# Another opening for an attention kernel with a per-batch bias: order of transfers and of the first tiles

## What was changed

The table of the bias and the stage numbers become one array, brought by one transfer at the head of SyncE's queue; before, ScalarE issued two. GpSimd copies the first 256 columns of it onto 12 of 128 cleared rows, and TensorE makes from them the bias of tiles 0 and 1 alone, which VectorE reads from PSUM; that of tiles 2 and 3 comes by a transfer. The first keys come behind the first queries, their high part is made on VectorE, and all low parts of keys are made there (two were GpSimd's). The keys of batch 1 (k_sb, half 1) were issued ahead of the values of batch 0 and of all moves; now they are issued behind the moves of tile 0, a 256 KB piece of queries and the bias of batch 1. TensorE does the scores of tiles 0 to 3, then the values of tile 0, the scores of tile 4, the values of tile 1. The lists of ScalarE, VectorE and GpSimd are put in another order. The loop is the same.

```diff
--- before.py
+++ after.py
...
 
-POOL_K = (0, 2)
+FIRST_K = 1
 
 OPENING = 6
 OPENING_SP = 5
-OPENING_PE = 5
-
-
-def attention(nc, x_p, x_t, x_first, f_p, f_t, f_first, stage, embed, embed_rows, out):
+OPENING_PE = 3
+
+
...
@@ -251,35 +249,39 @@
             def load_first_queries(j):
                 sp.dma_start(q_sb[:, 0, j, :, :], x_first[j, :, :, :]).then_inc(first_q_loaded[j], 16)
 
+            sp.dma_start(small_sb[:, :], small).then_inc(small_loaded, 16)
+            load_first_queries(0)
             load_first_keys(0)
-            load_first_queries(0)
             load_first_keys(1)
             load_first_keys(2)
             load_first_queries(1)
             load_first_keys(3)
+
+            sp.wait_ge(stage_ready, 1)
+            row0 = sp.value_load(stage_row[0:1, 0:1], min_val=0, max_val=2 * STAGES - 1)
+            row1 = sp.value_load(stage_row[0:1, 1:2], min_val=0, max_val=2 * STAGES - 1)
+            sp.dma_start(bias[:, 0, FIRST_Q:, :], embed_rows[bass.ds(row0, 1), :, FIRST_Q * P:]).then_inc(bias_loaded[0], 16)
             load_first_queries(2)
             load_first_queries(3)
+            load(sp, v_sb[:, 0, :, :], f_p, 0, 0, v_loaded[0])
+            sp.wait_ge(exp_done, 1)
+            move_probabilities(0, 0)
+
+            sp.dma_start(q_sb[:, 1, 0, :, :], x_t[1, :, 0, :, :]).then_inc(second_q_loaded, 16)
+            sp.dma_start(bias[:, 1, :, :], embed_rows[bass.ds(row1, 1), :, :]).then_inc(bias_loaded[1], 16)
             load(sp, k_sb[:, 1, :, :], f_t, 1, 0, k_loaded[1])
-
-            sp.dma_start(q_sb[:, 1, 0, :, :], x_t[1, :, 0, :, :]).then_inc(second_q_loaded, 16)
-            sp.wait_ge(stage_ready, 1)
-            load_bias(0, 1)
-            load(sp, v_sb[:, 0, :, :], f_p, 0, 0, v_loaded[0])
+            sp.wait_ge(exp_done, 2)
+            move_probabilities(0, 1)
             sp.dma_start(q_sb[:, 1, 1:, :, :].rearrange("p j n s -> p j (n s)"), x_t_rows[1, :, 1:, :]
                          ).then_inc(q_loaded[1], 16)
-            sp.wait_ge(exp_done, 1)
-            move_probabilities(0, 0)
-            sp.wait_ge(exp_done, 2)
-            move_probabilities(0, 1)
-            load(sp, x_sb[:, 0, :, :], x_p, 0, 0, x_loaded[0])
             sp.wait_ge(exp_done, 3)
             move_probabilities(0, 2)
-            load(sp, v_sb[:, 1, :, :], f_p, 1, 0, v_loaded[1])
+            load(sp, x_sb[:, 0, :, :], x_p, 0, 0, x_loaded[0])
             sp.wait_ge(exp_done, 4)
             move_probabilities(0, 3)
-
-            sp.wait_ge(pool_klo_done, len(POOL_K))
-            sp.wait_ge(klo_done, C - len(POOL_K))
+            load(sp, v_sb[:, 1, :, :], f_p, 1, 0, v_loaded[1])
+
+            sp.wait_ge(klo_done, C)
             load(sp, k_sb[:, 0, :, :], f_t, 2, 0, k_loaded[0])
             sp.wait_ge(qlo_done, C)
             load(sp, q_sb[:, 0, :, :, :].rearrange("p j n s -> p j (n s)"), x_t_rows, 2, 0, q_loaded[0])
...
@@ -302,6 +304,12 @@
         def _(pool):
             pool.iota(own_i[:, :], pattern=[[0, 1]], base=-STAGES, channel_multiplier=1).then_inc(own_ready, 1)
             pool.memset(idle_sb[:, :], 0.0).then_inc(idle_ready, 1)
+
+            pool.wait_ge(embed_cleared, 1)
+            pool.wait_ge(small_loaded, 16)
+            pool.tensor_copy(embed_sb[:2 * STAGES, :, :],
+                             small_sb[:, :FIRST_Q * P].bitcast(F32).rearrange("p (j s) -> p j s", s=P)
+                             ).then_inc(embed_ready, 1)
 
             def add_bias(m, c):
 
@@ -335,20 +343,18 @@
                 low_values(m, c + LEAD_V_LO)
                 add_bias(m, c + LEAD_BIAS)
 
-            def low_first_keys(n):
-                pool.wait_ge(khi_done, n + 1)
-                pool.tensor_tensor(k_lo[:, 0, n, :], k_sb[:, 0, n, :], k_hi[:, 0, n, :].bitcast(F32), ALU.subtract
-                                   ).then_inc(pool_klo_done, 1)
-
-            for n in POOL_K:
-                low_first_keys(n)
+
+            pool.wait_ge(qlo_done, FIRST_Q)
             add_bias(0, 2)
             add_bias(0, 3)
+            low_values(0, 0)
+            low_values(0, 1)
+            low_values(0, 2)
             add_bias(0, 4)
-            for n in range(C):
-                low_values(0, n)
-            for n in range(C + 1, 2 * C):
-                add_bias(0, n)
+            low_values(0, 3)
+            add_bias(0, 5)
+            add_bias(0, 6)
+            add_bias(0, 7)
             low_values(0, 4)
             low_values(0, 5)
             add_bias(0, 8)
...
@@ -415,19 +422,10 @@
                 high_values(m, c + LEAD_V_HI)
 
 
-            act.dma_start(stage_i[:, :], stage.rearrange("(n b) -> n b", n=1).broadcast_to([2 * STAGES, B])
-                          ).then_inc(stage_loaded, 16)
-            act.wait_ge(embed_cleared, 1)
-            act.dma_start(embed_sb[:2 * STAGES, :], embed).then_inc(embed_loaded, 16)
-
             act.wait_ge(probe_ready, 1)
             act.activation(probe[:, :], probe[:, :], ACT.Exp).then_inc(probe_ready, 1)
-            high_keys(0, 0)
             high_queries(0, 0)
             high_keys(0, 1)
-
-            act.wait_ge(bias_in_psum, 1)
-            act.activation(bias[:, 0, 1:, :], ps_bias[:, 1:, :], ACT.Copy).then_inc(bias_loaded[0], 16)
             high_keys(0, 2)
             high_keys(0, 3)
             high_queries(0, 1)
@@ -435,28 +433,28 @@
             high_queries(0, 2)
             high_queries(0, 3)
             exponentials(0, 1)
-            high_keys(0, 4)
-            high_keys(0, 5)
-            high_keys(0, 6)
-            high_queries(0, 4)
-            exponentials(0, 2)
-            high_keys(0, 7)
             high_values(0, 0)
             high_values(0, 1)
+            high_values(0, 2)
+            exponentials(0, 2)
+            high_values(0, 3)
+            high_probabilities(0, 0)
+            high_keys(0, 4)
+            high_queries(0, 4)
+            high_keys(0, 5)
             exponentials(0, 3)
-            high_probabilities(0, 0)
-            high_values(0, 2)
-            high_values(0, 3)
-            exponentials(0, 4)
+            high_keys(0, 6)
+            high_keys(0, 7)
             high_probabilities(0, 1)
             high_queries(0, 5)
+            exponentials(0, 4)
+            high_probabilities(0, 2)
             high_queries(0, 6)
-            high_probabilities(0, 2)
+            high_probabilities(0, 3)
             high_queries(0, 7)
+            exponentials(0, 5)
             high_values(0, 4)
             high_values(0, 5)
-            exponentials(0, 5)
-            high_probabilities(0, 3)
             high_values(0, 6)
             high_keys(0, 8)
             high_keys(0, 9)
...
@@ -486,7 +484,10 @@
             def low_keys(m, c):
                 if exists(m, c):
                     half, n = c // C % 2, c % C
-                    low(m, c, k_lo[:, half, n, :], k_sb[:, half, n, :], k_hi[:, half, n, :], klo_done, khi_done)
+                    if opening(m, c, 0):
+                        dve.wait_ge(first_khi_done, 1)
+                    low(m, c - FIRST_K, k_lo[:, half, n, :], k_sb[:, half, n, :], k_hi[:, half, n, :], klo_done,
+                        khi_done)
 
             def low_probabilities(m, c):
...
@@ -540,15 +541,15 @@
                 inverse(m, c - LAG_SUM)
                 result(m, c - LAG_O)
 
-            dve.memset(embed_sb[:, :], 0.0).then_inc(embed_cleared, 1)
             dve.memset(probe[:, :], 0.0).then_inc(probe_ready, 1)
+            dve.memset(embed_sb[:, :, :], 0.0).then_inc(embed_cleared, 1)
             dve.memset(onehot[:, :], 0.0).then_inc(setup_step, 1)
 
 
             dve.wait_ge(own_ready, 1)
             dve.tensor_copy(own_f[:, :], own_i[:, :]).then_inc(setup_step, 1)
-            dve.wait_ge(stage_loaded, 16)
-            dve.tensor_scalar(stage_f[:, :], stage_i[:, :], float(-STAGES), float(STAGES - 1), ALU.max, ALU.min
+            dve.wait_ge(small_loaded, 16)
+            dve.tensor_scalar(stage_f[:, :], small_sb[:, S:], float(-STAGES), float(STAGES - 1), ALU.max, ALU.min
...
@@ -556,49 +557,52 @@
             dve.tensor_scalar(stage_row[:, :], stage_f[0:1, :], float(STAGES), None, ALU.add
                               ).then_inc(stage_ready, 1)
 
-
-            dve.wait_ge(bias0_in_psum, 1)
-            add_first_bias(0, ps_bias0[:, :P])
+            dve.wait_ge(bias_in_psum, 1)
+            add_first_bias(0, ps_bias[0][:, :P])
+            dve.wait_ge(first_k_loaded[0], 16)
+            dve.tensor_copy(k_hi[:, 0, 0, :], k_sb[:, 0, 0, :]).then_inc(first_khi_done, 1)
             low_queries(0, 0)
+            low_keys(0, 0)
             low_keys(0, 1)
-            dve.wait_ge(bias_loaded[0], 16)
-            add_first_bias(1, bias[:, 0, 1, :])
+            low_keys(0, 2)
+            dve.wait_ge(bias_in_psum, 2)
+            add_first_bias(1, ps_bias[1][:, :P])
             low_keys(0, 3)
             low_queries(0, 1)
             maximum(0, 0)
             low_queries(0, 2)
             maximum(0, 1)
```

(106 more changed lines are left out.)

## What the kernel has to compute

```python
bias = braak_embed[braak_stages][..., None]     # (32, 512, 1)
q = x + bias                                    # x: (32, 512, 512) float32
attn = jnp.einsum('bsd,btd->bst', q, f)         # f: (32, 512, 512) float32, keys and values
attn = jax.nn.softmax(attn, axis=-1)
return x + jnp.einsum('bst,btd->bsd', attn, f)
```

## Baseline

| | before |
|---|---|
| time, median of 3 runs | 712.18 us (711.66 to 712.52) |
| the profiled execution's own time | 711.85 us |
| its span in the profile | 710.0 us |
| TensorE matmuls busy | 703.6 us, 99% of the span |
| VectorE, ScalarE, GpSimd busy | 523.1, 366.0, 336.7 us |
| DMA, main queue: share of 16 engines | 95.3% |
| granted TensorE clock | full in every slice of the span |

### Profiler output for the unedited kernel

One profiled execution on the slowest core, in us unless ns is written; L12 is line 12 of the kernel. 1 busy time (PEld: TensorE's weight loads), 2 busy tenths in 40 slices (PEclk: granted clock), 3 DMA queues, 4 the chain that ended last, 5 costly groups with the idle time before them and its releaser, 6 DMA issues.

```text
span 710.0 us, 11793 instructions
## 1 busy us (share of the span) xinstructions
PE 703.6 (99%) x3093; PEld 579.6 (82%) x3093; DVE 523.1 (74%) x904; ACT 366.0 (52%) x771; POOL 336.7 (47%) x262
## 2 busy tenths in 40 slices
PE   8999999999999999999999999999999999999998
PEld 5788888888888888888888888888888888888887
DVE  5797877777777767776777777777767776778675
ACT  5664555455445544554555455545544554455431
POOL 4675544535554355444554543554444545535520
PEclk9999999999999999999999999999999999999999
DMA  9999999999999999899999999999999999999835
GB/s 322 321 368 334 278 298 302 312 292 303 302 292 306 295 323 304 272 307 291 316 298 305 310 293 293 304 306 305 310 292 309 281 319 309 294 294 297 276 97 182
DMA packets 116271, 209.70 MB, mean 295 GB/s; under 512 B 12948, under 2 KB 78740, under 8 KB 100256
## 3 DMA queue, kind: packets, MB, share of 16 engines
q1 hardware_dynamic: 116208, 209.50, 95.3%
q10 hardware_dynamic: 48, 0.03, 0.0%
HBM read 142.37 MB, written 33.55 MB: 248 GB/s over the span
## 4 chain that ended last, share of the span: by engine, by line
PE 97%; DVE 1%; DMA 1%; SPq 0%; ACT 0%; issue 0%
PE ps_o L614 49%; PE ps_s L614 48%; DMA k_sb<-in_fside_first 1%; DVE k_lo L480 0%; DVE q_lo L480 0%; SPq L249 0%; SPq L252 0%; DVE negmax L502 0%; ACT k_hi L382 0%; DVE ps_pT L518 0%; ACT pT_hi L400 0%; DVE o_sb L531 0%; DVE rowinv L510 0%
## 5 line engine op out<-in xcount | busy, mean ns | idle before, releaser
L331 POOL TENSOR_TENSOR v_lo<-v_sb,v_hi 128x512 fp32r<-128x512 f32 x128 | 170.0, 1329 | 245.2 <-ACT v_hi L392 245.2
L407 ACT ACTIVATE p_sb<-ps_s,negmax 128x512 f32<-128x512 f32 x128 | 88.0, 688 | 323.2 <-DVE negmax L502 323.1
L324 POOL TENSOR_TENSOR q_sb<-q_sb,bias 128x512 f32<-128x512 f32 x126 | 168.5, 1338 | 100.6 <-DMA q_sb<-in_x_t 98.8
L502 DVE TENSOR_REDUCE negmax<-ps_s 128x1 f32<-128x512 f32 x128 | 88.5, 691 | 154.1 <-PE ps_s L614 154.1
L614 PE MATMUL ps_s<-k_hi,q_lo 128*128 128x512 f32 x512 | 137.7, 390 | 0.3 <-DVE q_lo L480 0.3
L614 PE MATMUL ps_s<-k_lo,q_hi 128*128 128x512 f32 x512 | 137.8, 390 | 0.1
L614 PE MATMUL ps_s<-k_hi,q_hi 128*128 128x512 f32 x512 | 137.8, 390 | 0.0
L614 PE MATMUL ps_o<-v_hi,pT_hi 128*128 128x512 f32 x512 | 136.9, 389 | 0.7 <-ACT pT_hi L400 0.7
L614 PE MATMUL ps_o<-v_lo,pT_hi 128*128 128x512 f32 x512 | 136.7, 388 | 0.0
L614 PE MATMUL ps_o<-v_hi,pT_lo 128*128 128x512 f32 x512 | 136.4, 388 | 0.0
L614 PEld LDWEIGHTS ps_o<-v_hi,pT_hi 128*128 128x128 f32 x512 | 95.9, 188 | 21.4 <-ACT pT_hi L400 1.1
(11 more groups left out here) (37 smaller groups left out, 300.2 us busy)
## 6 DMA issues: line engine op xcount, KB each, us to landing
v_sb<-in_fside SPq DMA_DIRECT2D x32, 1024.0 KB, 8.9
pb_sb<-p_sb SPq DMA_DIRECT2D x512, 64.0 KB, 5.1
x_sb<-in_x SPq DMA_DIRECT2D x32, 1024.0 KB, 8.2
out<-o_sb SPq DMA_DIRECT2D x127, 256.0 KB, 8.6
k_sb<-in_fside_t SPq DMA_DIRECT2D x31, 1024.0 KB, 8.9
q_sb<-in_x_t SPq DMA_DIRECT2D x30, 1024.0 KB, 8.9
bias<-in_embed_rows SPq DMA_DIRECT2D x31, 256.0 KB, 7.8
k_sb<-in_fside_first SPq DMA_DIRECT2D x4, 256.0 KB, 5.3
```

The costliest lines, as they stand in the source:

```text
L324: pool.tensor_tensor(tile, tile, rows, ALU.add).then_inc(q_ready, 1)
L331: pool.tensor_tensor(v_lo[:, half, n, :], v_sb[:, half, n, :], v_hi[:, half, n, :].bitcast(F32), ALU.subtract).then_inc(vlo_done, 1)
L407: act.activation(p_sb[:, c % 4, :], ps_s[c % 4][:, :], ACT.Exp, bias=negmax[:, c % 4:c % 4 + 1], accum_out=rowsum[:, c % 4:c % 4 + 1]).the ...
L502: dve.reduce_max(negmax[:, c % 4:c % 4 + 1], ps_s[c % 4][:, :], axis=AX.X, negate=True).then_inc(max_done, 1)
```

## On the chip

Slower: a run takes 0.76% more time than it did.

| | before | after |
|---|---|---|
| median of 4 runs | 711.94 us (711.66 to 712.52) | 717.34 us (717.14 to 717.62) |
| the profiled execution's own time | 711.85 us | 717.18 us |
| its span in the profile | 710.0 us | 715.3 us |
| TensorE matmuls busy | 703.6 us | 705.2 us |
| the values of tile 1 begin at | 26.96 us | 32.12 us |

The ratio after to before is 1.0076, with a 95% interval of 1.0064 to 1.0089: 5.4 us slower. The two spans differ by 5.3 us, and the last row of the table accounts for 5.2 of them.

A forecast was written before the change was run, and what follows sets the result against it. The prediction took TensorE as never waiting behind the opening, so only the time at which it comes through the opening counts. A loss of 1.0 us there added to 712.18 gave 713.2 us, range 709.8 to 715.2.

The forecast's parts named there:

- the late keys: Opening: batch 1's keys, issued behind tile 0's moves, start the values of tile 1 at 28.0 against 26.96, 1.0 us lost.
- the chances: Whole kernel's time against before: faster 0.29, within 0.2% 0.36, slower 0.35.
- The landing of the keys: Opening, SyncE's queue: batch 1's keys issued near 15.7 us, landing taken as 20.4; a 1 MB transfer had taken 5.9.
- The series behind them: From the keys' landing to tile 1's values: about eleven steps in series of 0.6 to 0.7 us, 7.6 in all.
- The sum: Whole kernel: 712.18 us before plus 1.0 lost in the opening makes 713.2, no change beyond 0.2%.
- 2.72 us a product: Behind the opening: TensorE never waits, and twelve matmuls take 2.72 us each product to the end.
- The way to slower: Opening: keys share the queue with tile 1's moves, land near 22, each microsecond passes on whole: 714.8 us.
- The gain at the head: Opening's start: first matmul near 6.0 us against 7.04, tile 0's scores end near 10.5, tile 1 no longer stalls.
- the keys came by 17.5: Way to faster, in the opening: keys landed by 17.5 us keep most of the 2.8 us gain, time near 710.2.
- Tile 0's values: Opening, TensorE: now one product earlier, done near 21.4 us with five products, 2.8 us ahead of the old pace.

## Looking back

### Why the prediction was wrong

The main cause of the measured 5.4 us is that the keys of batch 1 now come behind the moves of tile 0. They landed at 23.16 us instead of 12.6, and ScalarE waited 5.20 us for them. The high and low keys, tile 3's exponentials and tile 1's transpose followed in series, and the values of tile 1 began at 32.12 us instead of 26.96. In the kernel before, this one transfer moved to that place and nothing else changed was enough for such a loss: 717.76 us instead of 711.62. It isn't the only thing that holds the changed kernel: with the keys alone issued early again, 1.5 of the 5.4 us came back, and in that kernel's trace the new lists held the values of tile 1 until 32.48 us. The prediction named the late keys and gave them 1.0 us net; it was right in kind and wrong in size, and the range and the chances were set by the size.

- **The landing of the keys (the term that failed).** The prediction put the issue at 15.7 us and the landing at 20.4, that is 4.7 us, although the row that it leaned on had 5.9 for 1 MB; other transfers of 1 MB in the same stretch of the kernel before took 8.1 to 9.5 (medians). The issue came at 15.29, the landing 7.87 us later at 23.16: 2.8 us more than the sum had. With no transfer issued behind them they still took 6.98 us, so the delay lay mostly in what was ahead of them or in the queue itself: from 16 to 18 us it moved 111 and 115 GB/s with 1.5 MB issued, and only then 342 and more.
- **The series behind them (short too).** From the landing to the values of tile 1 the prediction had 7.6 us, measured 32.12 - 23.16 = 9.0. Two things side by side made the excess, and by these rows either alone would have made most of it: the slow low keys told here, and the lower clock told below. The last two low keys took 2.79 us together, where two at 0.69 would take 1.38, while GpSimd was adding three biases from 26.98 to 31.64. The Trainium skill, "SBUF — State Buffer", section "Who interferes with whom", says that a VectorE instruction with two inputs in SBUF contends with a GpSimd instruction that reads SBUF. The trace agrees: 0.69 us for a low key alone, up to 1.78 here.
- **The sum.** 1.0 us predicted, 2.8 for the landing and 1.4 for the series make 5.2, the measured shift of the values of tile 1. Everything behind went at 2.72 us a product, as predicted. The way to slower that the prediction named (landing near 22, 714.8 us) stopped short of the landing and left the series as it was.
- **The gain at the head.** The first matmul was forecast near 6.0 us and came at 5.50; tile 0's scores were forecast to end near 10.5 and ended near 9.7. But that such a gain would reach the end if only the keys came by 17.5 is refuted. With the keys early, landed at 17.0 us, the kernel took 715.47 us; with the keys early and the lists mended (the high queries of tile 4 behind the four high keys, the last low values ahead of tile 4's bias), 714.49; with the head alone and everything behind it as before, 713.78 against 711.67. There TensorE was through five scores by 22.1 us and stood for 2.1 us until the moves had landed at 22.8 and were prepared.
- **A stall that was not forecast.** Tile 0's values, which were to run from about 18.6 to 21.4 without a break, waited 1.77 us for the last low part of batch 0's values. In GpSimd's list it stood behind the bias of tile 4, which came by a transfer and was taken up at 20.06. It cost nothing here, since the keys came later still.
- **The clock.** The prediction left it out. From about 25.2 to 31.9 us it was at the lower level of 1.2 GHz (0.50 in the windows of one microsecond), behind 3.6 us with 0.5 us of matmuls, and the last ten matmuls of tile 4's scores took 4.55 us instead of 2.27. The high probabilities of tile 1 were ready at 31.8, and the scores ended at 32.28, so on top of the slow low keys the clock cost at most 0.5 us here; had the low keys been quick, it would by these rows have held TensorE to the same 32.28. The Trainium skill, "TensorE: Matmul & The Clock Gate", section "HAM oscillation — how this bites in real kernels", describes such a fall after idle gaps; the trace agrees.

How the 5.4 us divide is known in part. Putting everything behind the head back gave back 3.3 us. The order of all transfers put back, with the lists and TensorE's order as changed, made it worse, 720.60 us, and the lists mended alone gave 716.67, within its interval the same as the change. The 2 us that stay with the head alone are seen in its trace: the moves of tile 0 took 7.5 us to land instead of 4.2, TensorE stood and its clock fell to 1.2 GHz, and the values of tiles 0 and 1 began 0.8 us later and took 1.0 us longer than before the change. Why the moves took so long isn't settled: with two pieces of queries issued in the 1.6 us in which SyncE had issued nothing, the time was 713.77.

### What to carry to other kernels

An opening is a budget of the transfer queue. Before a transfer is moved ahead of another, write down for both when they land, at the latency that this queue shows in the same stretch, and who needs each first; here the values of tile 0 gained 5.4 us by the early moves (18.04 against 23.48), and the keys lost 10.6 (23.16 against 12.6). The transfers, each engine's list and TensorE's order are one schedule: transfers or lists changed singly left the kernel 3.9 us (keys early), 4.7 us (lists mended) and 8.9 us (all transfers put back) above the old one. An earlier first matmul, here by 1.5 us, was worth nothing while a later product waited for a landing that did not come sooner.

### What the runs showed of the hardware

- Small moves leave the queue underfed. SyncE took 0.62 us or a little more to issue each move of 64 KB, so at most 106 GB/s, and from 12 to 15 us, with moves nearly alone in the queue, the rate was 108 to 174 GB/s, with the DMA engines busy for 0.37 to 0.47 of the time, against 410 to 424 before the change.
- The large transfers behind such moves started slowly: 111 and 115 GB/s from 16 to 18 us with 1.5 MB issued and the DMA engines busy for 0.73 to 0.78 of the time, then 342 and 446. The cause stays open.
- The same four moves of tile 0 took 2.2 to 2.6 us to land in a thin queue; with the large transfers ahead of them they took 4.2 us (median) in the kernel before and 7.5 with the head of the change alone.
- The same transfers land at different times from one execution to the next. The changed kernel, the two kernels with only the lists altered and the one in which SyncE waits for the keys' landing issue the same transfers at the same times up to the moves at 11.4 us or later; their first four pieces of keys, of 256 KB, took 3.9, 3.3, 4.6 and 4.1 us (medians) to land. In the profiled execution of the kernel with the keys early, the slowest of its four, it was 5.2 us.
- With the new head and the old rest the time was less steady: 712.25 to 714.67 us over eight executions, and 711.35 to 715.55 over ten with two pieces of queries issued sooner, against 711.38 to 712.59 over eleven of the kernel before. The changed kernel, with the same head, was steady (717.14 to 717.62 over four), so the head alone doesn't explain it.
- The granted clock read 1.00 from 1 to 10 us in every trace here, and yet the pace differed. In the profile of the head alone, tile 0's matmuls followed each other at 0.43 us until 10.3, the pace of the lower level (at a granted 0.51, ten took 4.55 us); in that of the changed kernel, with the same head, at 0.23 from 6.95 where nothing was waited for.
